# Layer one's self-attention: exponentials kept in the score's PSUM bank, normalised from there into SBUF

## The diff under test

For layer one alone, the exponential is written back into the score's own PSUM bank; the normalisation reads that bank and writes `probs`. Scores, and the two places after the loop that waited for exponentials, now wait for the normalisation's semaphore (for layer two, the two score semaphores stay as they were). The normalisation also waits until the transposes of the same tile of the group before are done. The order of instructions on each engine stays.

```diff
@@ score(s, a, i), TensorE
                 if g:
-                    pe.wait_ge(z.exp, g - 4 + i + 2)
+                    pe.wait_ge(z.probs if k == 0 else z.exp, g - 4 + i + 2)
@@ after the loop, k == 0, TensorE
-                pe.wait_ge(z.exp, 4 * g + 2)
+                pe.wait_ge(z.probs, 4 * g + 2)
                 begin(0)
...
-                pe.wait_ge(z.exp, 4 * g + 4)
+                pe.wait_ge(z.probs, 4 * g + 4)
                 begin(HT)
@@ exp(g, i), ScalarE
-                act.activation(probs[:, i, :], bank[SCORE_BANKS[i]][:, :], ACT.Exp,
+                scored = bank[SCORE_BANKS[i]][:, :]
+                act.activation(scored if k == 0 else probs[:, i, :], scored, ACT.Exp,
                                bias=neg_max[:, n % 8:n % 8 + 1], scale=1.0,
                                accum_out=sums[:, n % 8:n % 8 + 1]).then_inc(z.exp, 1)
@@ normalise(g, i), VectorE
                 dve.wait_ge(z.recip, n // 2 + 1)
-                dve.tensor_scalar(probs[:, i, :], probs[:, i, :], recips[:, n % 8:n % 8 + 1], None,
+                if k == 0 and g:
+                    dve.wait_ge(z.probs_turned, n - 3)
+                raised = bank[SCORE_BANKS[i]][:, :] if k == 0 else probs[:, i, :]
+                dve.tensor_scalar(probs[:, i, :], raised, recips[:, n % 8:n % 8 + 1], None,
                                   ALU.mult).then_inc(z.probs, 1)
```

## What the kernel has to compute

```python
h = _ada_ln(x, t, n1_w, n1_b)
q = (h @ Wq).reshape(b, n, heads, -1)
k = (h @ Wk).reshape(b, n, heads, -1)
v = (h @ Wv).reshape(b, n, heads, -1)
sim = jnp.einsum('bihd,bjhd->bhij', q, k) * scale
attn = jax.nn.softmax(sim, axis=-1)
out = jnp.einsum('bhij,bjhd->bihd', attn, v).reshape(b, n, -1)
x = out @ Wo + bo + x
```

## The kernel as it stood

| | |
|---|---|
| time, median of 3 runs | 415.31 us (414.34 to 422.94) |
| profiled execution, its own time | 414.0 us |
| span of its slowest core | 412.0 us |
| busy: TensorE / VectorE / ScalarE / GpSimd | 370.6 / 306.3 / 231.7 / 215.0 us |
| L1151 exponential, 96 of 128x512 | 65.6 us busy, 696 ns each |
| L1544 normalisation, 96 of 128x512 | 70.8 us busy, 779 ns each |
| L1531 row maximum, 96 of 128x512 | 61.9 us busy, 679 ns each |

### One profiled run, no edit

The page is one execution under the profiler, slowest core; times in us unless marked ns, Lnnn a source line. Parts: engine busy times, 40 slices in busy tenths (PEclk is TensorE's granted clock), DMA queues, the critical chain, the costliest instruction groups (busy, mean ns, idle before and its releaser), DMA issues.

```text
span 412.0 us, 7076 instructions; the slowest of 8 cores (408.9 to 412.0 us)
## 1 busy us (share of the span) xinstructions
PE 370.6 (90%) x2603; PEld 294.7 (72%) x2603; DVE 306.3 (74%) x619; ACT 231.7 (56%) x513; POOL 215.0 (52%) x259
## 2 busy tenths in 40 slices
PE   1899999999998889999999999997588898989987
PEld 0776666675665558999999899774365665879877
DVE  3687678788798973577756967669999997269563
ACT  2457677756876664178437325246667678442462
POOL 3797800205099920369623666676557673082660
PEclk9999999999999989999999999999989898999999
DMA  8931011104225220004200335010101113011000
GB/s 215 297 114 52 0 37 43 52 2 127 107 82 167 87 73 2 0 2 155 76 2 2 91 117 177 2 51 2 51 2 51 53 51 103 2 51 53 0 2 25
DMA packets 8832, 26.52 MB, mean 64 GB/s; under 512 B 1216, under 2 KB 2528, under 8 KB 8800
## 3 DMA queue, kind: packets, MB, share of 16 engines
q1 hardware_dynamic: 8512, 25.87, 19.4%
q10 hardware_dynamic: 288, 0.21, 0.2%
HBM read 25.82 MB, written 0.26 MB: 63 GB/s over the span
## 4 chain that ended last, share of the span: by engine, by line
PE 55%; DVE 23%; ACT 13%; issue 4%; DMA 2%; POOL 1%; SPq 0%; DVEq 0%; ACTq 0%
PE bank L552 31%; PE bank L662 8%; ACT probs L1151 7%; DVE probs L1544 6%; PE bank L650 5%; PE bank L636 5%; DVE neg_max L1531 3%; ACT probs_t_or_rot L1158 3%; PE bank L897 2%; DMA stage<-ada_w_dram 2%; PE bank L868 1%; DVE qk_or_ff_low L1497 1%; DVE ada_sums L1405 1%; ACT qk_or_ff_high L1124 1%; DVE h_low L1388 1%
## 5 line engine op out<-in xcount | busy, mean ns | idle before, releaser
L1151 ACT ACTIVATE probs<-bank,neg_max 128x512 f32<-128x512 f32 x96 | 65.6, 696 | 23.3 <-DVE neg_max L1531 23.2
L1544 DVE TENSOR_SCALAR probs<-probs,recips 128x512 f32<-128x512 f32 x96 | 70.8, 779 | 1.7
L1531 DVE TENSOR_REDUCE neg_max<-bank 128x1 f32<-128x512 f32 x96 | 61.9, 679 | 8.7 <-PE bank L636 8.5
L1158 ACT ACTIVATE probs_t_or_rot<-bank 128x512 f32<-128x512 f32 x96 | 52.4, 601 | 16.1 <-PE bank L650 16.0
L650 PEld LDWEIGHTS bank<-ident,probs 128*128 128x128 f32 x384 | 42.4, 144 | 21.0 <-issue 14.0
L650 PE MATMUL bank<-ident,probs 128*128 128x128 f32 x384 | 54.1, 284 | 2.1 <-DVE probs L1544 2.1
L662 PE MATMUL bank<-probs_t_or_rot,v_or_q 128*64 128x256 f32 x384 | 50.1, 406 | 1.9 <-ACT probs_t_or_rot L1158 1.6
L552 PE MATMUL bank<-h_high,qk_or_ff_high 128*128 128x256 f32 (+1 forms) x150 | 38.4, 338 | 11.7 <-issue 6.9
L417 POOL TENSOR_TENSOR qk_or_ff_low<-stage,qk_or_ff_high 128x256 fp32r<-128x256 f32 (+1 forms) x60 | 42.5, 741 | 2.9 <-ACT qk_or_ff_high L1083 2.3
L662 PEld LDWEIGHTS bank<-probs_t_or_rot,v_or_q 128*64 128x64 f32 x384 | 28.0, 143 | 20.5 <-issue 10.1
L552 PE MATMUL bank<-h_low,qk_or_ff_high 128*128 128x256 f32 (+1 forms) x150 | 36.2, 324 | 2.8 <-DVE h_low L1388 2.8
(11 more groups left out here) (137 smaller groups left out, 830.3 us busy)
## 6 DMA issues: line engine op xcount, KB each, us to landing
stage<-w_out_dram SPq DMA_DIRECT2D x12, 512.0 KB, 3.4
stage<-w_qk_dram SPq DMA_DIRECT2D x7, 512.0 KB, 4.5
stage<-w_ff_dram SPq DMA_DIRECT2D x6, 512.0 KB, 3.5
stage<-ada_w_dram SPq DMA_DIRECT2D x5, 512.0 KB, 3.4
stage<-w_v_dram SPq DMA_DIRECT2D x4, 512.0 KB, 7.1
stage<-w_xq_dram SPq DMA_DIRECT2D x4, 512.0 KB, 3.4
stage<-ctx_k_dram SPq DMA_DIRECT2D x4, 384.0 KB, 3.3
stage<-ctx_v_dram SPq DMA_DIRECT2D x4, 384.0 KB, 5.0
```

The costliest lines, as they stand in the source:

```text
L1151: act.activation(probs[:, i, :], bank[SCORE_BANKS[i]][:, :], ACT.Exp, bias=neg_max[:, n % 8:n % 8 + 1], scale=1.0, accum_out=sums[:, n % 8 ...
L1158: act.activation(probs_t(nq)[:, i % 2, :, it * P:it * P + P], bank[TURN_BANKS[i % 2]][:, :].rearrange("p (j i) -> p j i", j=JT), ACT.Copy) ...
L1531: dve.tensor_reduce(neg_max[:, n % 8:n % 8 + 1], bank[SCORE_BANKS[i]][:, :], AX.X, ALU.max, negate=True).then_inc(z.neg_max, 1)
L1544: dve.tensor_scalar(probs[:, i, :], probs[:, i, :], recips[:, n % 8:n % 8 + 1], None, ALU.mult).then_inc(z.probs, 1)
```

## On the chip

Run time went up by 3.4%.

The changed kernel takes 428.69 us in the median (427.88 to 437.29, 4 runs), where the kernel before took 414.82 us beside it. The ratio is 1.0344, 95% interval 1.0291 to 1.0397: slower by about 14 us. The median counts every run; the ratio leaves disturbed ones out. The profiled execution took 428.41 us, with a span of 426.4 us on its slowest core, core 2.

A forecast was written before the change was run, and what follows sets the result against it. In layer one's self-attention TensorE was taken as nearly full, VectorE close behind. The loop's 112.0 us would become about 122, 10 us more; less 1 us for undisturbed normalisations, the forecast was 424.5 us, range 415 to 431.

The forecast's parts named there:

- Where it acts: Layer one's self-attention: TensorE nearly full; next group's scores must wait for the second normalisation, shifting everything behind them on TensorE.
- The sum for the loop: Group 2's first to group 15's last scores: odd group about 8.0 us, even 10.1; about 122 us instead of 112.0.
- The price of the normalisation: Layer one's normalisation on VectorE, reading PSUM: estimated 0.69 us, against 487 ns median and up to 2530 ns in SBUF.
- The second half of the argument: Normalisation from PSUM: dearer than an undisturbed one in SBUF by 0.2 us, cheaper than one disturbed by GpSimd.
- The gain late in the stage: Undisturbed normalisations late in layer one's self-attention: 1 us taken off the loss.
- The step that failed: Sum from group 2's first to group 15's last scores: about 122 us, 10 us more.
- such pairs: An odd and an even group of the loop together: 18.1 us where 16.6 are taken now.
- The other side: VectorE bounds disturbed stretches; steady normalisation returns about 7 us, TensorE's stalls fall where it idled: 409 us.

## Afterwards

### Why the prediction was right, and what it missed

The main cause of the loss is the moved wait. In the changed kernel the next group's scores may not enter a PSUM bank until VectorE has normalised out of it, and TensorE, which runs in program order, stands still with independent work queued behind. The wait alone, with exponential and normalisation left in SBUF as they were, took the kernel from 415.23 to 430.2 us; the full change took it to 428.69. And with the weighing of an earlier group put in front of the wait, the changed kernel took 419.35 us, a ratio of 1.0079 to the kernel before: about 11 of the 14 us are back.

- *Where it acts.* The prediction said that TensorE is nearly full in this stage and that scores which start while normalisations still run would have to wait for the second one, with everything behind them. Held. In the loop, from group 2's first scores to group 15's last, TensorE's idle time went from 7.7 to 16.2 us on one and the same core, and the idle time before the scores' first product that is put down to a normalisation, none in the profile before, was 14.2 us.
- *The sum for the loop.* It was put at 122 us instead of 112, from 8.0 us for an odd group and 10.1 for an even one. Measured on core 6: 122.5 us, with 7.75 us for the odd groups and 9.4 to 11.5 for the even ones. This sum had no clock in it, though 2.0 of the 10.5 us are longer matmuls; so the pure wait, 8.5 us, was a little overrated, and that the total fits so closely is in part luck.
- *The price of the normalisation.* It was estimated at 0.69 us from other reads of PSUM; it is 0.746, never more than 0.753, and two in a row take 1.41 us. The second half of the argument, dearer where undisturbed and cheaper where GpSimd works, held in the sum: 45.7 us before, 45.1 after. The Trainium skill, "VectorE: DVE Perf Modes", section "Why PSUM operands drop a tier", says that an fp32 operand in PSUM holds an instruction to one element a cycle; the trace agrees in direction, 746 ns against 487 for the same 512 elements.
- *The gain late in the stage.* 1 us was taken off for steadier normalisations. It does not show: from scores of group 12 to the last ones of group 15, core 6 took 30.97 us before and 30.76 after, core 2 29.54 and 30.70. Whether the steadier normalisation pays for the wait there stays open. With the waits alone moved, from group 9's scores to the loop's end, the cores took 54.5 us at full clock and up to 62.6 at a lower one, and the changed kernel's 56.2 lies between.
- *The step that failed.* The sum stopped too early, at the loop's last scores: "over six such pairs and the last 14 us the stretch comes to about 122 us, 10 us more", and the prediction's time was that, less the 1 us of the gain. The two waits behind the loop were in the diff and had no term. The stretch behind the loop, up to cross-attention, grew from 29.1 to 32.3 us: 1.7 us more of idle time (29.10 - 28.89 before, 32.30 - 30.38 after) and 1.5 us more of busy time. Put in alone, these two waits gave 416.65 against 415.23 us, a ratio of 1.0049, about 2 us. With the 3.2 us the forecast of 424.5 would have been 427.7.
- *The other side.* Its mechanism was that the new stalls would fall where TensorE idled anyway while steadier normalisations save 7 us of a full VectorE. The half about VectorE is real: with a dearer normalisation in SBUF, 13.5 us more for VectorE, and the waits as before, the kernel took 9 us more, some 3 us of them at a lower granted clock. But TensorE's stalls did not fall where it idled anyway: its idle time doubled.

What stays open: a normalisation in SBUF of the PSUM form's price that GpSimd cannot stretch was not tried, so the 0.26 us an undisturbed normalisation pays is not measured by itself over the whole loop. Where GpSimd is mostly idle, from group 2's scores to group 9's, a normalisation about as dear, with the old waits, cost 2.5 us (60.7 against 58.2). And it is bounded: what is left when the wait has been filled is 3.3 us (1.1 to 5.4, from the ratio), and the stretch behind the loop, 30.85 us there against 29.1, is in that. The weighing in front of the scores was not tried on the kernel before, so what that order is worth without the new wait is not known.

### What to carry to other kernels

Work done in place in a PSUM bank lengthens the time for which that bank is held; before moving a step there, follow the next writer of the bank and ask what its engine has to do in program order in front of that wait, not behind it. If independent work is at hand, putting it ahead of the wait can return most of the loss, as it did here (11 of 14 us). And count every wait that a diff touches, also those behind the loop.

### What the runs showed of the hardware

**A pause can cost again through the clock.** In the changed kernel TensorE stood 1.96 us before scores, and the weighing that followed took 3.60 us instead of 1.95, all on core 2 (timeline):

```profile
58.78 0.50 PE L636 MATMUL bank<-qk_or_ff_high 64*128 64x512 f32 x2 [1.96 <-DVE probs L1548]
...
59.68 3.60 PE L662 MATMUL bank<-probs_t_or_rot,v_or_q 128*64 128x256 f32 x16
```

The windows of the same core over this stretch, before and then after, have the granted clock behind the five busy times:

```profile
57.00:67.00 10.00, 9.23 (x64) 6.18 (x61) 8.17 (x19) 6.48 (x17) 0.00 (x0) 1.00 0.31 79
```

```profile
57.00:67.00 10.00, 8.22 (x46) 5.11 (x47) 6.31 (x14) 5.54 (x14) 0.00 (x0) 0.83 0.26 79
```

The mean of 0.83 mixes the two levels, 2.4 and 1.2 GHz. From these scores to the next pair TensorE took 6.85 us instead of the 5.19 us of the next even group at full clock (65.63 - 58.78 against 83.24 - 78.05): 1.7 us lost to the clock. The 1.5 us of longer matmuls behind the loop is the same thing, at a mean of 0.95 in the changed kernel and 1.00 in the one before. Not every pause does it: one of 1.39 us, with only the two waits behind the loop moved, left the clock at 1.00, and 1.05 us before scores at 88.64 left the weighing at 1.95 us. Nor does one and the same pause do it every time: all eight cores stood 1.96 or 1.97 us at this place, and behind it the weighing took 3.27 to 3.60 us on five of them and 1.95 us on cores 0, 3 and 4. What decides it is not shown. The Trainium skill, "TensorE: Matmul & The Clock Gate", section "Part 1: The HAM clock gate (the "warmup" mystery)", says that the array's clock is gated to half when TensorE has not been busy and released when it has; both levels are seen here.

**A normalisation from PSUM is not disturbed by GpSimd.** From PSUM 64 of them lay between 740 and 753 ns, with GpSimd busy for 27.5 of 28 us in one stretch (core 6, 122 to 150 us); from SBUF the same instruction reached 2.53 us, and as a product of two tensors 2.90 us. The Trainium skill, "SBUF — State Buffer", section "Who interferes with whom", gives a VectorE instruction with at most one SBUF input, outside the two-port modes, no contention with GpSimd, and one with two SBUF inputs contention with a GpSimd instruction that reads SBUF; the form from PSUM and the product of two tensors fit this. The old form has one SBUF input and was stretched all the same, so by that page it would have to run in a two-port mode; no run here shows its mode.
